# Attention with group norm: input residuals on VectorE alone, the first q/k units interleaved by term, q and k kept in true units

**Profile.** One profiled execution on the slowest core, in us unless ns is written; L12 is line 12 of the kernel. 1 busy time (PEld: TensorE's weight loads), 2 busy tenths in 40 slices (PEclk: granted clock), 3 DMA queues, 4 the chain that ended last, 5 costly groups with the idle time before them and its releaser, 6 DMA issues. The chain is left out here.

```text
span 214.0 us, 4846 instructions; the slowest of 8 cores (212.5 to 214.0 us)
## 1 busy us (share of the span) xinstructions
PE 187.2 (88%) x1832; PEld 108.8 (51%) x1832; DVE 170.6 (80%) x365; ACT 144.6 (68%) x274; POOL 108.9 (51%) x66
## 2 busy tenths in 40 slices
PE   0076799899999999999999899998998988799993
PEld 0063243563566565646565556654554545467641
DVE  3579958768569856798989799899699989988653
ACT  2063655557588878877778789897987986759210
POOL 8808970003718366554555755957659554433000
PEclk9999589999999999999999999999999999999998
DMA  6990012400113340000013304000000000000025
GB/s 128 282 322 3 0 38 59 128 0 3 39 42 75 70 109 5 3 2 0 6 37 77 107 4 95 19 5 2 3 0 3 0 3 0 0 6 3 0 98 196
DMA packets 6303, 10.55 MB, mean 49 GB/s; under 512 B 1160, under 2 KB 2312, under 8 KB 6280
## 3 DMA queue, kind: packets, MB, share of 16 engines
q1 hardware_dynamic: 6280, 10.24, 17.9%
HBM read 3.93 MB, written 1.57 MB: 26 GB/s over the span
## 5 line engine op out<-in xcount | busy, mean ns | idle before, releaser
L948 POOL TENSOR_TENSOR p_lo<-p_f 128x1024 f16<-128x1024 f32 x43 | 85.8, 2001 | 79.0 <-ACT p_f L611 78.8
L611 ACT ACTIVATE p_f<-score_ps,score_scale 128x512 f32<-128x512 f32 x128 | 88.2, 698 | 28.3 <-PE score_ps L482 26.9
L762 DVE CUSTOM_DVE_ANT_0 pair_max<-sm_ps,excess 128x512 bf16<-128x512 f32 x64 | 43.8, 684 | 20.6 <-ACT excess L633 12.8
L496 PE MATMUL o_ps<-v_sb,p_f 128*128 128x97 f16 x512 | 52.4, 205 | 0.0
L481 PE MATMUL score_ps<-qx,kx 97*128 97x512 f16 x128 | 48.3, 378 | 2.2 <-DMA qx<-max_t 2.2
L498 PE MATMUL o_ps<-v_sb,p_lo 128*128 128x49 f16 x512 | 49.5, 184 | 0.0
L482 PE MATMUL score_ps<-qx,kx 96*128 96x512 f16 x128 | 48.6, 379 | 0.0
L496 PEld LDWEIGHTS o_ps<-v_sb,p_f 128*128 128x128 bf16 x512 | 41.7, 97 | 11.5
L776 DVE TENSOR_TENSOR p_lo<-p_f 128x512 f16<-128x512 f32 x42 | 45.8, 1098 | 0.0
L498 PEld LDWEIGHTS o_ps<-v_sb,p_lo 128*128 128x128 f16 x512 | 38.9, 96 | 11.4
L633 ACT ACTIVATE excess<-sm_ps 128x512 f32<-128x512 f32 x64 | 38.3, 599 | 6.5 <-PE sm_ps L464 6.5
(11 more groups left out here) (136 smaller groups left out, 251.7 us busy)
## 6 DMA issues: line engine op xcount, KB each, us to landing
kx<-qk SPq DMA_DIRECT2D x12, 192.0 KB, 3.3
p_f<-w_qkv_t SPq DMA_DIRECT2D x3, 576.0 KB, 9.3
x_res<-x SPq DMA_DIRECT2D x6, 256.0 KB, 5.5
out<-x_res SPq DMA_DIRECT2D x6, 256.0 KB, 2.1
qx<-qk SPq DMA_DIRECT2D x12, 96.0 KB, 2.3
wp_st<-w_proj_t SPq DMA_DIRECT2D x1, 576.0 KB, 10.6
kx<-qk SPq DMA_DIRECT2D x4, 128.0 KB, 2.4
qx<-qk SPq DMA_DIRECT2D x4, 64.0 KB, 2.0
```

The lines of the kernel that those rows point to most:

```text
L496: nc.tensor.matmul(bank[:, q * VW:q * VW + 2 * D + 1], p_hi[:, r, c], v_sb[:, mt, u, 0:2 * D + 1], start=(mt == 0 and q == 0), stop=False, ...
L611: nc.scalar.activation(p_f[:, g % PRING, :], score_ps[g % RING][:], ACT.Exp, scale=score_scale[:, 0:1]).then_inc(p_ready, 1)
L762: nc.vector.tensor_tensor_reduce(pair_max[:, k % 2, :], sm_ps[1][:], excess[:, k % 2, :], 1.0, LEAST, ALU.add, ALU.max, max_row[:, n % 2, ...
L948: nc.gpsimd.tensor_tensor(p_lo[:, r:r + 2, :], p_f[:, r:r + 2, :], p_hi[:, r:r + 2, :], ALU.subtract)\
```

**Starting point.**

| what | before |
|---|---|
| time, median of 3 runs | 216.41 us (215.9 to 218.01) |
| profiled execution: time / span of its slowest core | 215.45 us / 214.0 us |
| TensorE busy, share of the span | 187.2 us, 88% |
| VectorE busy | 170.6 us, 80% |
| ScalarE busy | 144.6 us, 68% |
| GpSimd busy | 108.9 us, 51% |
| granted TensorE clock, cores of the chip | 0.981 to 0.992 |
| TensorE waits in 12 to 56 us: for wqkv_lo / for h_hi of the last tile | 1.8 us / 1.4 us |

**Reference program.**

```
# x (8, 384, 32, 32) f32; w_qkv (1152, 384); w_proj (384, 384); b_proj (384)
def reference(x, w_qkv, w_proj, b_proj):          # for each image: 1024 tokens, 384 channels
    h = (x - mean_g) / sqrt(var_g + 1e-5)         # group norm, 32 groups of 12 channels
    q, k, v = split(h.T @ w_qkv.T)                # 8 heads of 48
    p = softmax(q @ k.T * 48 ** -0.5)             # per head, 1024 x 1024
    return x + ((p @ v) @ w_proj.T + b_proj).T
```

**Change tried.** The residuals h_lo of all three tiles are made by DVE, right after the residuals of the first q and the first k piece of the weights. GpSimd waits for all q/k weight residuals before its bias additions, which also get a second arithmetic operation (times 1.0). The power of the k weights is found before the last h_hi cast rather than after the first weight residual. TensorE no longer finishes the two q units before the two k units: it does high*high and low*high of q, then of k, then high*low of q, then of k; the sums over the v and proj weights come behind them. The q and k units are brought to true units when they leave PSUM (a scale tile qk_true on both ACT and DVE), so the exponent has a constant scale and the shift of the maxima a constant too.

```diff
+    WARM_SHORT = 12
...
-            def first_qk_units():
-                order = [(HI, HI, t) for t in range(CT)] + [(LO, HI, t) for t in range(CT)] + [(HI, LO, t) for t in H_LOW_ORDER]
...
+            def first_terms(first_unit, piece, w, h, first, last):
+                for t in range(CT):
+                    if h == LO:
+                        pe.wait_ge(hlo_dve, t + 1)
+                    elif w == HI and piece == FIRST_Q and t == CT - 1:
+                        pe.wait_ge(hhi_dve, 1)
+                    elif w == HI and piece == FIRST_Q and t > 0:
+                        pe.wait_ge(hhi_ready, h_pieces(t))
+                    for half in range(NH):
+                        i = first_unit + half
+                        number = AUX_NUMBER["qk", i]
...
+                        mm = qk_terms(aux_bank(number), i, [(t, w, h)], first and t == 0, last and t == CT - 1)
+                        if last and t == CT - 1:
+                            mm.then_inc(aux_full, 1)
+            def first_qk_units():
+                for first_unit, piece in ((0, FIRST_Q), (NH, FIRST_K)):
+                    pe.wait_ge(whi_ready, piece + 1)
+                    first_terms(first_unit, piece, HI, HI, True, False)
+                    pe.wait_ge(wlo_ready, piece + 1)
+                    first_terms(first_unit, piece, LO, HI, False, False)
+                for first_unit, piece in ((0, FIRST_Q), (NH, FIRST_K)):
+                    first_terms(first_unit, piece, HI, LO, False, True)
...
+            for i in range(2):
+                aux("gn", i)
+            w_all_sum(Q)
+            keep_warm(WARM_SHORT)
+            w_all_sum(K)
+            keep_warm(WARM - WARM_SHORT)
+            first_qk_units()
+            w_all_sum(V)
             w_all_sum(PROJ)
...
+                    if i == 0:
+                        act.wait_ge(qk_true_ready, 2)
+                    nc.scalar.activation(qk[:, 0, tile, c], bank[:], ACT.Copy, scale=qk_true[:, is_k:is_k + 1]).then_inc(aux_high_ready, 1)
...
-                nc.scalar.activation(p_f[...], score_ps[g % RING][:], ACT.Exp, scale=score_scale[:, 0:1]).then_inc(p_ready, 1)
+                nc.scalar.activation(p_f[...], score_ps[g % RING][:], ACT.Exp, scale=SCALE).then_inc(p_ready, 1)
...
-                    ins = nc.vector.tensor_tensor(qk[:, 1, tile, c], bank[:], qk[:, 0, tile, c], ALU.subtract)
+                    ins = nc.vector.scalar_tensor_tensor(qk[:, 1, tile, c], bank[:], qk_true[:, is_k:is_k + 1], qk[:, 0, tile, c],
+                                                         ALU.mult, ALU.subtract)
...
+            pair_power = w_power(K)
             dve.wait_ge(h_ready, len(H_PIECES))
             nc.vector.tensor_copy(h_hi[:, CT - 1, :], h_f[:, CT - 1, :]).then_inc(hhi_dve, 1)
             w_low(FIRST_Q)
-            pair_power = w_power(K)
-            for t in range(len(H_LOWS_ON_POOL), CT):
+            w_low(FIRST_K)
+            for t in range(CT):
                 h_low(t)
-            w_low(FIRST_K)
             score_factors(pair_power)
             w_low(OTHER_Q)
             w_low(OTHER_K)
...
-            for t in H_LOWS_ON_POOL:
-                pool.wait_ge(hhi_ready, h_pieces(t))
-                nc.gpsimd.tensor_tensor(h_lo[:, t, :], h_f[:, t, :], h_hi[:, t, :], ALU.subtract).then_inc(hlo_pool, 1)
+            pool.wait_ge(wlo_ready, OTHER_K + 1)
...
-                nc.gpsimd.tensor_scalar(x_res[:, t, :], x_res[:, t, :], bias_sb[:, t:t + 1], None, ALU.add).then_inc(res_ready, 1)
+                nc.gpsimd.tensor_scalar(x_res[:, t, :], x_res[:, t, :], bias_sb[:, t:t + 1], 1.0, ALU.add, ALU.mult).then_inc(res_ready, 1)
```

More of the change, by code:

```diff
@@ L53, in groupnorm_attention_kernel @@
     P_GAIN = 8 * LN2
+    ROOT_BIAS, MOST_LOG2 = 64, 9
     QK_ORDER = [t for j in range(CT) for t in (j, CT + j)]
@@ L154, in groupnorm_attention_kernel @@
         w_pair = sb("w_pair", [P, 1], F32)
-        score_scale = sb("score_scale", [P, 1], F32)
-        gain_shift = sb("gain_shift", [P, 2], F32)
+        root_exp = sb("root_exp", [P, 1], I32)
+        root_down = sb("root_down", [P, 1], F32)
+        qk_true = sb("qk_true", [P, 2], F32)
         out_scale = sb("out_scale", [P, 1], F32)
@@ L218, in groupnorm_attention_kernel @@
         FIRST_Q, FIRST_K, OTHER_Q, OTHER_K, ALL_V, ALL_PROJ = range(len(W_LOWS))
-        PIECE_OF_UNIT = {NH: FIRST_K, 2 * NH: OTHER_Q, 3 * NH: OTHER_K}
+        PIECE_OF_UNIT = {2 * NH: OTHER_Q, 3 * NH: OTHER_K}
         w_loaded = [sem(f"w_loaded{i}") for i in range(4)]
@@ L232, in groupnorm_attention_kernel @@
         gn_ready = sem("gn_ready")
-        factors_ready = sem("factors_ready")
+        qk_true_ready = sem("qk_true_ready")
         w_scaled = sem("w_scaled")
@@ L240, in groupnorm_attention_kernel @@
         hlo_dve = sem("hlo_dve")
-        hlo_pool = sem("hlo_pool")
         res_ready = sem("res_ready")
@@ L265, in groupnorm_attention_kernel @@
         last_done = sem("last_done")
-        H_LOWS_ON_POOL = (0, 1)
-        H_LOW_ORDER = (0, 2, 1)
         CONSTS = 4 + HEADS
@@ L355, in _ @@
             PROJ_TERMS = ((wp_hi, HI), (wp_hi, LO), (wp_lo, HI))
[L357 to L365, removed]
             def qk_terms(bank, i, terms, first, last):
@@ L374, in qk_terms @@
                 return mm
-            def first_qk_units():
-                order = [(HI, HI, t) for t in range(CT)] + [(LO, HI, t) for t in range(CT)] + [(HI, LO, t) for t in H_LOW_ORDER]
[L379 to L394, removed]
+            def first_terms(first_unit, piece, w, h, first, last):
[9 more added lines that the diff above has]
+                        number = AUX_NUMBER["qk", i]
+                        if first and t == 0:
+                            pe.wait_ge(hhi_ready, half + 1)
+                            if free_before(number):
+                                pe.wait_ge(aux_free, free_before(number))
+                        mm = qk_terms(aux_bank(number), i, [(t, w, h)], first and t == 0, last and t == CT - 1)
+                        if last and t == CT - 1:
+                            mm.then_inc(aux_full, 1)
@@ L601, in aux_high @@
                 if kind == "qk":
-                    to, src = qk[:, 0, QK_ORDER[i // NH], tokens(i % NH)], bank[:]
-                else:
-                    to, src = v_heads(i)[:, :, D:2 * D], bank[:, 0:C // 2].rearrange("p (h d) -> p h d", d=D)
-                nc.scalar.copy(to, src).then_inc(aux_high_ready, 1)
+                    tile, c = QK_ORDER[i // NH], tokens(i % NH)
+                    if i == 0:
+                        act.wait_ge(qk_true_ready, 2)
+                    is_k = int(tile >= CT)
+                    nc.scalar.activation(qk[:, 0, tile, c], bank[:], ACT.Copy, scale=qk_true[:, is_k:is_k + 1]).then_inc(aux_high_ready, 1)
+                else:
+                    nc.scalar.copy(v_heads(i)[:, :, D:2 * D], bank[:, 0:C // 2].rearrange("p (h d) -> p h d", d=D)).then_inc(aux_high_ready, 1)
             def exp(g):
@@ L610, in exp @@
                     act.wait_ge(pv_done, g - PRING + 1)
-                nc.scalar.activation(p_f[:, g % PRING, :], score_ps[g % RING][:], ACT.Exp, scale=score_scale[:, 0:1]).then_inc(p_ready, 1)
+                nc.scalar.activation(p_f[:, g % PRING, :], score_ps[g % RING][:], ACT.Exp, scale=SCALE).then_inc(p_ready, 1)
             def out_vlow(n):
@@ L719, in h_low @@
             def h_low(t):
-                dve.wait_ge(hhi_dve, 1)
+                if t == CT - 1:
+                    dve.wait_ge(hhi_dve, 1)
+                else:
+                    dve.wait_ge(hhi_ready, h_pieces(t))
                 nc.vector.tensor_tensor(h_lo[:, t, :], h_f[:, t, :], h_hi[:, t, :], ALU.subtract).then_inc(hlo_dve, 1)
@@ L731, in aux_out @@
                     tile, c = QK_ORDER[i // NH], tokens(i % NH)
-                    ins = nc.vector.tensor_tensor(qk[:, 1, tile, c], bank[:], qk[:, 0, tile, c], ALU.subtract)
+                    is_k = int(tile >= CT)
+                    if i == 0:
+                        dve.wait_ge(qk_true_ready, 2)
+                    ins = nc.vector.scalar_tensor_tensor(qk[:, 1, tile, c], bank[:], qk_true[:, is_k:is_k + 1], qk[:, 0, tile, c],
+                                                         ALU.mult, ALU.subtract)
                 elif kind == "v":
@@ L769, in half_maxima @@
                     dve.wait_ge(dve_step, first_zeros)
-                nc.vector.tensor_scalar(first_neg[:, :, XR] if n == 0 else max_neg[:, n % 2, :], max_row[:, n % 2, :], -1.0 / SHIFT_UNIT, gain_shift[:, 1:2],
+                nc.vector.tensor_scalar(first_neg[:, :, XR] if n == 0 else max_neg[:, n % 2, :], max_row[:, n % 2, :], -1.0 / SHIFT_UNIT, P_GAIN / SCALE / SHIFT_UNIT,
                                         ALU.mult, ALU.add).then_inc(max_ready, 1)
@@ L814, in score_factors @@
                 chain(nc.vector.tensor_tensor(w_pair[:], w_up[:, Q:Q + 1], w_up[:, K:K + 1], ALU.mult))
```

(9 more changed lines are left out.)

**Forecast.** A chain through DVE, TensorE and ACT to k_diff at 32.75 us bounds the kernel; k_diff 4 us earlier, perhaps 1 us back, scales under 0.3 us: about 3.7 us less, 212.7 us, range 210.9 to 215.0.

**After the run.** The edit saved 3.0% of the run time.

The changed kernel takes 210.14 us (median, 210.0 to 210.34) against 216.25 us for the kernel before in the same comparison: ratio 0.970, 95% interval 0.965 to 0.976, 6.1 us less. Measured again in another group it took 210.23 us against 215.96 us, ratio 0.973 (0.9705 to 0.9747).

What follows compares the result with a forecast made beforehand.

Steps and rivals of the forecast that it cites:

- VectorE held up by GpSimd's residuals: Prologue, DVE beside GpSimd's h_lo: h_hi cast takes 2.49 us, first weight residual 2.47; alone 0.6 to 1.1 and 0.6.
- TensorE at half clock because it was starved: First q/k units: TensorE, starved until 22.4 us, then runs 13 matmuls at 0.42 us each; at full clock 0.21.
- k_diff, the step that starts the search for row maxima, 4 us earlier, near 28.7 us: End of prologue chain: low*high starts at 19.1 to 19.6, matmuls done near 26, k_diff near 28.7, 4 us earlier.
- The interleaved unit order hides the first h_lo: TensorE's q/k units: interleaving hides DVE's three h_lo ending at 23.3 us (1.1 us each); alternative 25.5 (1.83 each).
- The GpSimd bias additions get longer but lie off the path: GpSimd after the residuals: the longer additions lie off the path; no size given.
- The constant scale, like the scaled copies, costs or saves under 0.3 us: Exponent and copies of q/k out of PSUM: constant scale and scaled copies should cost or save under 0.3 us.
- The strongest way to no gain: TensorE stays at half clock after short waits: 30 matmuls at 0.42 us end at 32 us, kernel 217 us.

**Why the prediction was wrong in size.**

The prediction was 212.7 us with a range from 210.9 to 215.0 us; 210.14 us were measured, against 216.25 us before. It forecast a gain of 3.7 us, all in the prologue, and 6.1 us came: 3.7 us in the prologue and 2.0 us in the steady loop by the medians over the cores, with 0.4 us not assigned.

**The main cause of the gain** is that GpSimd no longer works on the input residuals beside VectorE. With two of the three residuals given back to GpSimd, and nothing else altered in the changed kernel, it took 214.73 us instead of 210.23, and the first exponent started at 48.0 us instead of 43.0 (medians over the cores). That is later even than the 46.65 us of the kernel before: without this part the rest of the new prologue cost 1.4 us, which no run separated. **The second cause**, which the prediction lacked, is the constant scale of the exponent: 606 instead of 698 ns for each of 128 exponents. With only that scale read from a tile again the changed kernel took 212.4 us; with only the constant scale and the true units put into the kernel before, that kernel went from 215.96 to 213.93 us.

Point by point:

- **VectorE held up by GpSimd's residuals: right.** The prediction took the 2.49 us cast of h_hi for 0.6 to 1.1 us alone and the 2.47 us weight residual for 0.6; they took 0.68 and 0.57 us. With the residuals back on GpSimd the cast took 2.30 us and ended 0.57 us behind GpSimd's first residual, the weight residual again one step behind its second. The Trainium skill, SBUF — State Buffer, section SBUF: two separate sides, describes this as an exclusive lock on a port pair that GpSimd and VectorE share, held for a whole instruction; for these residuals the trace agrees.
- **TensorE at half clock because it was starved: right.** It did 13 instructions from 22.4 to 28 us at clock 0.50 before, and 28 at 1.00 after; with GpSimd's residuals back it was at 0.50 again.
- **k_diff, the step that starts the search for row maxima, 4 us earlier, near 28.7 us: right.** In the medians over the cores low*high of q began at 19.4 us (forecast 19.1 to 19.6), the four units ended at 26.0 (near 26), k_diff started at 28.15 instead of 32.3, and the first exponent 3.7 us earlier. The prediction's sum was 3.7 us too, though it did not say how its 4 us became 3.7.
- **The interleaved unit order hides the first h_lo: true of TensorE, and worth nothing.** Finishing the q units before the k units leaves waits of 0.53 us for h_lo, but ScalarE then squares the proj weights while TensorE is at k; the kernel took 210.28 us, the same.
- **The GpSimd bias additions get longer but lie off the path: wrong in both, at little cost.** They became shorter, 1.1 us instead of 2.9 each, by the extra multiplication by 1.0. And k_diff, which lies on the path, took 0.82 to 1.30 us instead of 0.42 on the four cores of the changed kernel where it met one. Written with one operation, the additions made the kernel slower, about 212.2 us (0.9825 of 216.03; 210.79 to 213.16 in single executions): the next small VectorE operation was stretched too, 0.52 to 0.89 us instead of 0.16 on four cores, and on one of them the granted clock fell to 0.68. The shares of the two were not separated.
- **The constant scale, like the scaled copies, costs or saves under 0.3 us: this is the step that failed.** It was worth 2.0 to 2.2 us. The prediction gave neither a reason nor a duration for an exponent without its scale tile. The busy shares would have borne it out, as ScalarE was busy 68% and idle before its exponents for 28 us, and they mislead here. The loop behind the first exponent took 166.8 us in both kernels with the scale from a tile and 164.9 us in all with the constant, whatever the prologue was. TensorE's wait for the row maxima (1.7 us from 60 to 200 us before, 2.3 us with the tile put back, no row of it after) is where it shows: between exponents ScalarE makes excess, the operand of the row maxima; VectorE waited 11.3 us for it with the tile put back and 3.1 us without (10.2 to 13.1 us in the kernel before, over its cores), and TensorE needs the bank that VectorE frees. That the constant scale gave the time is shown by two runs, one way and the other; that it came through excess is read from these waits.

The scaled copies out of PSUM did become dearer, 0.69 instead of 0.59 us on ScalarE and 0.74 instead of 0.67 us on VectorE; put into the kernel before with the constant scale and nothing else, they moved the median first exponent only from 46.65 to 46.7 us.

The strongest way to no gain, TensorE falling to half clock and staying there, did not come about on any core of the changed kernel: their mean granted clocks are 0.996 to 1.000.

**What to carry to other kernels.**

An engine with a third of its time idle can still cost time: look whose small operation stands behind its frequent long one. Shortening 128 exponents by 92 ns each removed 11.2 us of busy time and saved 2 us, through another product of the same engine. And before work is given to GpSimd to relieve VectorE, look in the trace for VectorE instructions that end one clean duration behind a GpSimd instruction: here each was stretched by almost 2 us, and TensorE paid again in its clock.

**What the runs showed of the hardware.**

- A multiplication by 1.0 after the addition made GpSimd's tensor_scalar on 128x1024 f32 faster: 1.1 us against 2.8 to 2.9 us for the addition alone, in the same kernel. Why is open.
- VectorE, when it met such an addition, came free at the same moment in both forms, counted from the addition's start: k_diff (0.42 us alone) ended 1.38 to 1.39 us after it, on four cores with the addition of 1.1 us (28.17 us and 28.25 + 1.30 = 29.55 us on one of them) and on three with that of 2.8 us (28.22 and 28.29 + 1.32 = 29.61), and a 128x1 operation (0.16 us alone) ended 1.12 to 1.13 us after the start of the longer one on four cores. Where the two started within 0.01 us of each other, on three cores, k_diff took 0.45 to 0.46 us and the addition 1.35 to 1.37 instead of 1.12. So one of the two waits for the other, but a lock held for the whole instruction does not describe the addition of 2.8 us: k_diff ended 1.45 us before it did.
- On the slowest core of the changed kernel the first six q matmuls took 2.77 us, 0.43 us apart, though the granted clock of that stretch reads 1.00; six matmuls from 22.51 us took 1.46 us. Six other cores had 1.81 to 2.68 us for the same six. The granted clock alone did not tell this difference, and no run here explains it.
